# A four-part graph network: steps, signals and fixed orders of single tiles in place of whole steps

**Profile.** The page is one execution under the profiler, slowest core; times in us unless marked ns, Lnnn a source line. Parts: engine busy times, 40 slices in busy tenths (PEclk is TensorE's granted clock), DMA queues, the critical chain, the costliest instruction groups (busy, mean ns, idle before and its releaser), DMA issues.

```text
span 3533.1 us, 50513 instructions
## 1 busy us (share of the span) xinstructions
PE 3183.4 (90%) x14552; PEld 2381.9 (67%) x14552; DVE 2029.2 (57%) x7394; ACT 1791.9 (51%) x3015; POOL 1382.5 (39%) x1504
## 2 busy tenths in 40 slices
PE   6899988999889998899988998889988899888997
PEld 5767667676676766676666766666667666676675
DVE  6744667446664467644676446764457545585455
ACT  4554455544554446644465443654546544465443
POOL 4344343443434424344243442434424344143441
PEclk9999999999999999999999999999999999999999
DMA  5000000000000000000100001000000000000000
GB/s 178 1 1 1 19 31 1 1 1 19 31 1 1 1 29 22 1 1 1 43 7 1 1 1 43 7 1 1 19 26 7 1 1 19 25 7 1 1 1 13
DMA packets 34955, 49.70 MB, mean 14 GB/s; under 512 B 2128, under 2 KB 24400, under 8 KB 34640
## 3 DMA queue, kind: packets, MB, share of 16 engines
q1 hardware_dynamic: 34640, 46.03, 4.1%
HBM read 37.64 MB, written 8.39 MB: 13 GB/s over the span
## 4 chain that ended last, share of the span: by engine, by line
PE 53%; issue 20%; DVE 11%; POOL 9%; ACT 5%; DVEq 0%; POOLq 0%; DMA 0%; SPq 0%; ACTq 0%
PE ring L713 37%; PE ring L792 9%; POOL Z L503 3%; PE ring L707 3%; DVE junk L990 3%; PE ring L700 2%; POOL HX L518 2%; DVE Z L1007 2%; DVE junk L968 2%; POOL norm_c L479 2%; PE ring L828 2%; ACT Z L606 1%; ACT Z L616 1%; DVE stats L925 1%; DVE ring L996 1%
## 5 line engine op out<-in xcount | busy, mean ns | idle before, releaser
L713 PE MATMUL ring<-HT,FW 128*128 128x512 f32 x1536 | 675.4, 594 | 36.8 <-ACT HT L551 28.2
L713 PEld LDWEIGHTS ring<-HT,FW 128*128 128x128 f32 x1536 | 287.3, 190 | 379.3 <-issue 358.8
L503 POOL TENSOR_TENSOR Z<-Z,MN 128x512 f32<-128x512 f32 x320 | 368.2, 1184 | 385.2 <-ACT Z L606 385.2
L477 POOL TENSOR_TENSOR norm_c<-mv,c_neg 128x4 f32<-128x4 f32 x160 | 39.1, 245 | 1112.2 <-DVE mv L953 1112.2
L616 ACT ACTIVATE Z<-Z,ab 128x512 f32<-128x512 f32 x576 | 375.4, 712 | 171.9 <-DVE Z L1007 171.6
L503 POOL TENSOR_TENSOR Z<-Z,MT 128x512 f32<-128x512 f32 x256 | 288.1, 1158 | 378.3 <-ACT Z L606 378.3
L1007 DVE TENSOR_TENSOR Z<-Z,ring 128x512 f32<-128x512 f32 x576 | 363.1, 683 | 116.5 <-PE ring L700 76.3
L713 PE MATMUL ring<-FW,V 128*128 128x256 f32 x1536 | 366.9, 382 | 16.4 <-ACT G L551 14.0
L606 ACT ACTIVATE Z<-ring,ab 128x512 f32<-128x512 f32 x576 | 346.4, 686 | 45.6 <-PE ring L700 45.6
L713 PE MATMUL ring<-FW,G 128*128 128x256 f32 x1536 | 362.8, 379 | 0.0
L574 ACT ACTIVATE Z<-Z,norm_c 128x256 f32<-128x256 f32 x192 | 99.5, 589 | 509.0 <-POOL norm_c L480 509.0
(11 more groups left out here) (137 smaller groups left out, 5357.0 us busy)
## 6 DMA issues: line engine op xcount, KB each, us to landing
Z<-in_adj SPq DMA_DIRECT2D x16, 1024.0 KB, 7.1
V<-in_x SPq DMA_DIRECT2D x16, 512.0 KB, 4.1
out<-Z SPq DMA_DIRECT2D x16, 512.0 KB, 3.3
FW<-in_L_gnn_W SPq DMA_DIRECT2D x6, 1024.0 KB, 10.3
W<-in_L_gnn_W SPq DMA_DIRECT2D x2, 512.0 KB, 8.6
s_row<-in_L_gnn_attn_w SPq DMA_DIRECT2D x6, 128.0 KB, 10.6
fb2row<-in_L_gnn_b SPq DMA_DIRECT2D x1, 384.0 KB, 5.7
g1row<-in_L_gnn_g SPq DMA_DIRECT2D x1, 384.0 KB, 6.2
```

What stands on the lines that cost most here:

```text
L503: pool.tensor_tensor(z[:, t, :], z[:, t, :], masks(u, n)[0][:, t, :], ALU.add).then_inc(S["masked"][u], 1)
L713: ins = pe.matmul(b[:, 0:width], lhs(k), rhs(k), start=(k == 0), stop=(k == chunks - 1))
```

**Timings so far.**

- time, median of 3 runs: 3540.16 us (3539.58 to 3540.86)
- the profiled execution: its own time, its span: 3534.89 us, 3533.1 us
- TensorE matmuls busy: 3183.4 us (90%), 14552 instructions
- TensorE weight loads busy: 2381.9 us (67%)
- VectorE busy: 2029.2 us (57%), 7394 instructions
- ScalarE busy: 1791.9 us (51%), 3015 instructions
- GpSimd busy: 1382.5 us (39%), 1504 instructions
- mean granted TensorE clock: 0.97
- DMA: 49.70 MB, mean 14 GB/s

**Computes.**

```python
h = relu(layernorm(x))
x = x + L0(adj, h)      # two attention layers: 4 heads of 128 (elu), then 1 head of 256
h = relu(layernorm(x))
x = x + L1(h, adj)      # 3 times: attention, layernorm, gelu(h @ W1) @ W2 (256 -> 1024 -> 256), layernorm
h = relu(layernorm(x))
x = x + L2(h, adj)      # one attention layer
h = relu(layernorm(x))
x = x + L3(h, adj)      # the dot layer, below

# attention of L0, L1 and L2 (one head): a score is a sum of two per-node numbers
s = leaky_relu(a_src[i] + a_dst[j], 0.2);  s = where(mask, s, -inf)
out = softmax(s) @ values
# L3
h3 = h @ W.T + b
s  = where(adj == 0, -inf, (h3 @ attn) @ h3.T)
out = elu(softmax(s) @ h3)
```

**Patch.**

- A step that worked on four tiles is split into steps of one tile: norm, scaled, turn, max (five steps, the fifth for the maxima), weights, score, the value projections, turn1, proj2, up (eight), down (two halves per tile), gather (six steps). The orders of all four engines are new and have one digit for each of the smaller steps, and unit 1 is behind by other numbers of steps.
- The signals "normed", "z" and "dotexp" are raised for each tile; TensorE transposes a tile when that tile is ready. "up" and "down" wait for their inputs one chunk at a time.
- The first head's rows ("max" 0) stand ahead of the value projections on TensorE.
- In the dot layer, maxima and exponentials are done in pairs of tiles, and the last output steps alternate by tile.
- Statistics are aggregated tile by tile (`settle`), each with a wait and a one-element memset; gather readouts begin after two reciprocals. VectorE raises its own semaphore 110 times per graph, before 78.
- At the start the first layer's weights are loaded ahead of the first adjacency matrix, the two offset rows have a semaphore of their own, the folding of the first layer's score weights goes without a wait after each of its operations, and the products of the dot layer's weights are made ahead of unit 1's first step and not ahead of everything.

```diff
@@ -37,47 +37,77 @@
 FFN_PARTS = 4
 ATT_L1, ATT_L2 = HEADS + 1, HEADS + 4
 
+MAX_STEPS, GATHER_STEPS = 5, 6
+
 
 def steps_of():
 
-    s = [("mask", 0), ("moments", ("n", 0)), ("norm", 0), ("turn", 0), ("proj1", 0), ("max", 0)]
+    def tiles(name, n, count=4):
+        return [(name, (n, i)) for i in range(count)]
+
+    s = [("mask", 0), ("moments", ("n", 0))] + tiles("norm", 0) + tiles("turn", 0)
+    s += [("proj1", 0)] + tiles("max", 0, MAX_STEPS) + [("proj1", 1 + t) for t in range(4)]
     for h in range(HEADS):
-        s.append(("weights", h))
+        s += tiles("weights", h)
         if h + 1 < HEADS:
-            s.append(("max", h + 1))
+            s += tiles("max", h + 1, MAX_STEPS)
         if h:
             s.append(("elu", h - 1))
-        s.append(("gather", h))
-    s += [("elu", HEADS - 1), ("turn1", 0), ("proj2", 0), ("max", HEADS), ("weights", HEADS), ("gather", HEADS)]
-    s += [("moments", ("n", 1)), ("norm", 1)]
+        s += tiles("gather", h, GATHER_STEPS)
+    s += [("elu", HEADS - 1)] + [("turn1", c) for c in range(4)] + [("proj2", t) for t in range(4)]
+    s += tiles("max", HEADS, MAX_STEPS) + tiles("weights", HEADS) + tiles("gather", HEADS, GATHER_STEPS)
+    s += [("moments", ("n", 1))] + tiles("norm", 1)
     for l in range(LAYERS):
         a = ATT_L1 + l
-        s += [("score", l), ("max", a), ("weights", a), ("gather", a)]
-        s += [("moments", ("a", 2 * l)), ("scaled", 2 * l), ("turn", 1 + l)]
-        s += [("up", (l, i)) for i in range(FFN_PARTS)]
-        s += [("down", (l, i)) for i in range(FFN_PARTS)]
+        s += tiles("score", l) + tiles("max", a, MAX_STEPS) + tiles("weights", a) + tiles("gather", a, GATHER_STEPS)
+        s += [("moments", ("a", 2 * l))] + tiles("scaled", 2 * l) + tiles("turn", 1 + l)
+        s += [("up", (l, f)) for f in range(8)]
+        s += [("down", (l, t, half)) for t in range(4) for half in range(2)]
         s += [("moments", ("a", 2 * l + 1))]
         if l < LAYERS - 1:
-            s.append(("scaled", 2 * l + 1))
-    s += [("resid", 0), ("moments", ("n", 2)), ("norm", 2)]
-    s += [("score", LAYERS), ("max", ATT_L2), ("weights", ATT_L2), ("gather", ATT_L2)]
-    s += [("moments", ("n", 3)), ("norm", 3), ("turn", 4), ("dotproj", 0), ("dotscore", 0), ("dotturn", 0)]
-    s += [("dotout", 0)]
+            s += tiles("scaled", 2 * l + 1)
+    s += [("resid", 0), ("resid", 1), ("moments", ("n", 2))] + tiles("norm", 2)
+    s += tiles("score", LAYERS) + tiles("max", ATT_L2, MAX_STEPS) + tiles("weights", ATT_L2)
+    s += tiles("gather", ATT_L2, GATHER_STEPS)
+    s += [("moments", ("n", 3))] + tiles("norm", 3) + tiles("turn", 4)
+    s += [("y", 0), ("y", 1), ("h", 0), ("h", 1)] + [("dots", t) for t in range(4)]
+    s += [("dotturn", t) for t in range(4)] + [("probread", c) for c in range(4)]
+    s += [("dotout", 0), ("dotout", 1), ("out", 0), ("dotout", 2), ("out", 1), ("dotout", 3), ("out", 2), ("out", 3)]
     return s
 
 
 STEPS = steps_of()
...
-BEHIND = {"PE": 7, "DVE": 5, "ACT": 2, "POOL": 5}
+BEHIND = {"PE": 19, "DVE": 26, "ACT": 14, "POOL": 69}
 ORDER = {
-    "PE": ("11111001010001001011001010110001100100011011101110100110001010101000001101101010011101001110"
-           "01010110011001001010101101001100101010001101000111010101101011101001000101010111101001011010"),
-    "DVE": ("11000111011100010000101011010100010010110011110011101100001010011111010110001000001110000100"
...
-             "10100010001001000110110100101000001010111000011011101110110000010011111101101100100011101111"),
+    "PE": ("11100111011101110011101000100000000010010100111011100010010100001010001100111011100010011011"
...
-DVE_LINKS = 78
+DVE_LINKS = 110
...
             (G[0][:, 1, :], ad1.rearrange("h f -> (h f)").partition_broadcast(P)),
             (W1[:, :, :], w1.rearrange("(k p) n -> p k n", p=P)),
+        ]
+        offset_loads = [
+            (b2row[:, :], b2.partition_broadcast(P)),
             (b1row[:, :], b1.partition_broadcast(P)),
...
-            load(0, 0)
+            load_x(0, 0)
             for dst, src in layer1_loads:
                 sp.dma_start(dst, src).then_inc(s_w1, 16)
+            load_adj(0, 0)
+            for dst, src in offset_loads:
+                sp.dma_start(dst, src).then_inc(s_b, 16)
+            load_x(1, 0)
             for dst, src in dot_loads:
                 sp.dma_start(dst, src).then_inc(s_w3, 16)
-            load(1, 0)
+            load_adj(1, 0)
             for dst, src in layer2_loads:
...
                     elif name == "norm":
-                        act.wait_ge(S["rstd"][u], done(g, "rstd", ("n", n)))
-                        for t in range(T):
-                            src = XV(u)[:, t, :] if n == 0 else X[u][:, t, :]
-                            ins = act.activation(HX[u][:, t, 0:D], src, ACT.Relu,
-                                                 bias=norm_c[u][:, 3, t:t + 1], scale=norm_c[u][:, 1, t:t + 1])
-                        ins.then_inc(S["normed"][u], 1)
+                        m, t = n
+                        if t == 0:
+                            act.wait_ge(S["rstd"][u], done(g, "rstd", ("n", m)))
+                        src = X[u][:, t, :] if m else XV(u)[:, t, :]
+                        act.activation(HX[u][:, t, 0:D], src, ACT.Relu, bias=norm_c[u][:, 3, t:t + 1],
+                                       scale=norm_c[u][:, 1, t:t + 1]).then_inc(S["normed"][u], 1)
...
+                    elif name == "dots":
+                        if n % 2 == 0:
+                            act.wait_ge(freed(u, ("dots", n + 1)), readout(g, ("dots", n + 1)))
+                        act.activation(Z[u][:, n, :], Z[u][:, n, :], ACT.Exp, bias=dmax[u][:, 1, n:n + 1],
+                                       accum_out=dden[u][:, n:n + 1]).then_inc(S["dotexp"][u], 1)
+                    elif name == "probread":
+                        read(G[u][:, n, :], lambda b: b[:, :], ("probT", n))
...
                         pe.wait_ge(s_w, 16 * len(loads))
                     if name == "mask":
+                        if first and u == 1:
+                            fold_dots()
                         pe.wait_ge(S["edged"][u], done(g, "edged", 0))
                         for c in range(T // 2):
...
                     elif name == "turn":
-                        if n in (0, 4):
-                            pe.wait_ge(S["normed"][u], done(g, "normed", 0 if n == 0 else 3))
-                            src = HX[u][:, :, 0:D]
+                        m, t = n
+                        if t == 0:
+                            for c in range(KC):
+                                begin(("turn", m, c))
+                        if m in (0, 4):
+                            pe.wait_ge(S["normed"][u], done(g, "normed", (0 if m == 0 else 3, t)))
+                            src = HX[u][:, t, 0:D]
                         else:
-                            pe.wait_ge(S["z"][u], done(g, "z", 2 * (n - 1)))
-                            src = Z2[u][:, :, D:2 * D]
+                            pe.wait_ge(S["z"][u], done(g, "z", (2 * (m - 1), t)))
+                            src = R1(u, t)
                         for c in range(KC):
...
+                    elif name == "proj1":
+                        t = n - 1
+                        product_of(("values1", t), D1, lambda k: HT[u][:, k, t * P:(t + 1) * P],
+                                   lambda k: W1[:, k, :], KC)
...
                     elif name == "up":
-                        l, part = n
-                        if part == 0:
-                            for c in range(KC):
-                                after(("turn", l + 1, c))
-                        for f in range(part * FC // FFN_PARTS, (part + 1) * FC // FFN_PARTS):
-                            product_of(("up", l, f), N, lambda k: FW1[:, l, k, f * P:(f + 1) * P],
-                                       lambda k: HT[u][:, k, :], KC)
+                        l, f = n
+                        b = begin(("up", l, f))
+                        for k in range(KC):
+                            after(("turn", l + 1, k))
+                            ins = pe.matmul(b[:, :], FW1[:, l, k, f * P:(f + 1) * P], HT[u][:, k, :],
+                                            start=(k == 0), stop=(k == KC - 1))
+                        ins.then_inc(s_mm[u], 1)
                     elif name == "down":
-                        l, t = n
-                        if t == 0:
-                            for f in reversed(range(FC)):
-                                after(("up", l, f))
-                        product_of(("down", l, t), D, lambda k: hidden(u, k)[:, t * P:(t + 1) * P],
-                                   lambda k: FW2[:, l, k, :], FC)
-                    elif name == "dotproj":
+                        l, t, half = n
+                        b = bank(u, ("down", l, t)) if half else begin(("down", l, t))
+                        for k in range(half * T, half * T + T):
```

(211 more changed lines are left out.)

624 lines of the change are left out of this document (289 added, 335 removed).

**Estimate beforehand.** The prediction took TensorE to bound the kernel. Its terms, 55 + 20 + 15 + 10 + 15 - 25 = 90 us gained, gave 3450 us, between 3385 and 3515.

**Outcome.** Change in run time: -4.6%.

The changed kernel takes 3375.23 us (median of 4 runs, 3372.85 to 3380.01), the kernel before 3539.87 us beside it. The ratio is 0.9537, with a 95% interval of 0.952 to 0.9553: 4.6% faster, 165 us. The forecast was 3450 us and at least 3385.

The account below looks back on a forecast made before the run.

Parts of the forecast that it names:

- That TensorE bounds the kernel, and that only its idle time and its clock can move: In the loop TensorE is busy 802 of each 883 us; a new order can win only about 40 us per turn.
- The clock: TensorE's busy time moves only with the clock, granted at 0.97; the sum had no term for it.
- Half of the waits for the column maxima (55 of 111 us): TensorE's waits of 88.2 and 23.0 us for column maxima: half of the 111 us gone, 55 us gained.
- The dot layer, 20 us by single tiles: Dot layer's transposes wait 30.1 us for all four exponentials of a unit; with single tiles about 20 us go.
- Single exponentials, 15 us gained: TensorE's waits for single exponentials, 29.3 us, were to give 15 us.
- Transposed rows, 10 us: TensorE's waits for transposed rows, 41.2 us, a readout's latency, were to give 10 us.
- Start and end, 15 us: Dot weights met later at the start and the second unit's shorter lone end: together 15 us gained.
- 25 us lost to gates and signals on VectorE and to tiles of the other unit inside an awaited chain: Extra VectorE gates and signals, and the other unit's tiles inside a chain TensorE awaits: about 25 us back.

**Why the prediction was right in its direction and wrong in its size.**

**Main cause.** The new orders let TensorE do other work while a chain of the other unit runs, and the signals of single tiles let it take up what those orders put close behind its producer. Alone, the signals gain little and these orders lose. With the new steps and signals in the old orders the kernel took 3527.1 us (12.7 us faster than before), with the new orders and waits for whole steps 3644.66 us (105 slower), and with both 3375.23 us (165 faster). With one kind of signal made whole again the changed kernel lost 79.6 us (dot layer), 137.2 (matmul inputs) or 69.6 (normalised tiles), and 269.4 with all three. Of the gain, 110.3 us are idle time of TensorE and 51.1 us are its busy time at a higher granted clock.

**That TensorE bounds the kernel, and that only its idle time and its clock can move: right.** The matmuls are the same 14552, and with VectorE's 39.2 us of added work the kernel is still 165 us faster. But the prediction also called the idle time (about 40 us of a turn) all that a new order can win, and there it was wrong.

**The clock: the step that failed most.** The forecast named the clock, granted at 0.97, and then had no term for it. The clock gave 51.1 of the 161.4 us of the span. In the kernel before, behind a wait of 4.40 us, 16 transposes took 3.62 us at a granted clock of 0.50, and such 16 take 1.91 elsewhere. With those waits filled by useless transposes the kernel before became 31.6 us faster and its own matmuls 56.4 us shorter, so a wait of this kind costs its own length and also a stretch at half the clock behind it. These are the two levels, 1.2 and 2.4 GHz. The Trainium skill, "TensorE: Matmul & The Clock Gate", under "Part 1: The HAM clock gate", says that a gate passes either half or all of the clock's pulses, by how busy the array has been recently; the trace agrees, with the halved rate behind the 4.40 us wait and the full rate when that wait is filled.

**Half of the waits for the column maxima (55 of 111 us): too small.** They fell from 111.2 to 20.1 us, by 91.1. Splitting them into tiles did not do it: in the old orders they stayed at 100.5 us. The new orders did it, since in the new orders with waits for whole steps they were 16.2 us. The waits behind gather readouts on VectorE, left out of the sum, fell from 19.6 to 3.0 us as well.

**The dot layer, 20 us by single tiles: somewhat too large, and it takes the new orders as well.** The wait fell from 30.1 to 15.5 us, by 14.6; in the old orders, with the same signals, it stayed at 30.5. Its signals are worth 79.6 us in the new orders, because those orders rely on them.

**Single exponentials, 15 us gained: wrong in sign.** The wait for them grew from 29.3 to 44.9 us; with the waits for shifted tiles they went from 45.8 to 54.8 us (29.3 + 16.5 before, 44.9 + 9.9 after). In the heads' passes VectorE is nearly full (19.5 us busy of 20 in one stretch of the changed kernel, where TensorE is busy 15.2), so finer steps there may only choose which wait is met; no run tested that.

**Transposed rows, 10 us: about right.** The waits for them fell from 51.1 to 35.0 us, over all their lines.

**Start and end, 15 us: wrong.** Unit 0's second projection of the first turn comes 1.2 us sooner. From that of the last turn to the end the gain is 21.2 us, of which 16.9 is what a turn wins in that time (19.9 in 437.0 us). That leaves about 5 us, an estimate. TensorE no longer waits 15.7 us for the dot layer's weights, but 16.1 us for the first mask.

**25 us lost to gates and signals on VectorE and to tiles of the other unit inside an awaited chain: the size near by luck.** New waits came elsewhere. TensorE waits 33.2 us for normalised tiles, 4.0 before. And it waits 13.0 us for nothing that the profile shows, 3.7 before: six times, 0.8 to 2.9 us each, where its loop over turns jumps back, which the new order has put between two products of the dot layer. Four of the six are followed by 12 matmuls in 7.08 us, where 5.39 follow the two shorter ones, so the clock takes about 7 us more. What the gates and signals cost by themselves no run priced; with all of them in the old orders the kernel was 12.7 us faster than before.

The forecast was 3450 us, down to 3385, and the measured time is 3375. With the clock's measured 51 us it is 3399, and with 91 us in place of 55 for the maxima 3363, and the other misses together come to about 12 us the other way. The profile of before bounded the clock's term without giving it: 3183.4 us of busy time at a mean clock of 0.97 hold about 95 us that a full clock would save (an estimate from these two numbers). Half of that, as was taken for the maxima, is 48 us.

**What to carry to other kernels.**

Where each engine runs in a fixed order, change steps, signals and orders together: the small steps and their signals in the old orders moved 0.3%, the new orders with whole signals lost 3.0%, and both won 4.6%. When waits of some us on TensorE go, look for a stretch at half the clock behind each, by comparing the same group of matmuls behind a wait and elsewhere. And after a reordering, look which waits the new order has made dependent on a signal; each of them can be priced by making it whole again. Look too where the new order has put the place at which the loop jumps back.

**What the runs showed of the hardware.**

Work that computes nothing can make a kernel faster: 108.0 us of extra transposes put into waits of TensorE made the rest of its work 56.4 us shorter and the kernel 31.6 us faster. A wait need not be long for that. In the kernel before, two waits of 2.21 and 2.65 us one after the other were followed by 16 matmuls in 6.30 us, which take 3.64 at the full clock; it was granted at 0.57 from 1464 to 1470 us and at 1.00 from 1470 to 1480 (its timeline):

```profile
1459.17 0.65 PE L700 MATMUL ring<-ident,cols 128*128 128x128 f32 x4 [2.21 <-DVE cols L999]
1462.46 1.11 PE L700 MATMUL ring<-ident,cols 128*128 128x128 f32 x4 [2.65 <-DVE cols L999]
1463.95 6.30 PE L792 MATMUL ring<-HX,Z 128*128 128x257 f32 x16 [0.38 <-ACT Z L616]
1470.08 3.64 PE L713 MATMUL ring<-HX,Z 128*128 128x257 f32 x16
```

Not each wait does it: in the same kernel one of 1.63 us is followed by such 16 matmuls in 3.74 us. The changed kernel has such places too, as behind its wait of 3.91 us for a normalised tile, where four transposes take 1.06 us and not 0.60; the granted clock was 0.62 from 1722 to 1726 us. Which waits do it was not settled.
